# More context blocks before the loop, first layernorm later: a change of order in a fused cross-attention and expert kernel

## Chip, cores and metric

The kernel runs on one core of a Trainium2 chip. The metric is the device time of one execution in microseconds (us). Three executions of the kernel before gave a median of 1365.19 us (1365.08 to 1365.34).

## What is computed

A gated cross-attention layer, followed by a gated mixture of experts, for 64 batches of 256 tokens of width 256. The context has 64 x 77 rows.

```python
def attn(q_input, kv_input, Wq, Wkv, Wfc, fc_b, qn_w, kn_w):
    q = (q_input @ Wq).reshape(b, lq, 4, 64)
    k, v = split(kv_input @ Wkv)          # 4 heads of 64
    q, k = rms_norm(q, qn_w), rms_norm(k, kn_w)
    attn = softmax(einsum("bqhd,bkhd->bhqk", q, k) / 8)
    return (attn @ v).reshape(b, lq, 256) @ Wfc + fc_b

x = x + tanh(g_xattn) * attn(layernorm(x), ctx, ...)
x = x + tanh(g_ffn) * experts(layernorm(x), Wr, We)   # top 2 of 8, with a capacity
```

## The kernel before

The 64 batches are 32 pairs; one pair is 512 tokens, four tiles of 128. The context's 4928 rows are cut into 39 blocks of 128 rows. A block goes through this chain: PE transposes it (`ctx_transpose`), ACT and DVE copy its high and low part (`ctx_hi`, `ctx_lo`), PE multiplies it with Wkv (`kv`, six matmuls of 512 columns), ACT squares K (`k_sq`) and copies V (`v_nat`), DVE sums the squares (`k_ss`) and makes V's low part (`v_lo`), POOL raises to the power -1/2 (`k_ve`, `k_r`), DVE scales K in place (`k_scale`, which the trace shows as `k_sq<-bk..,k_r`), PE transposes K (`k_transpose`), ACT copies it (`kT_part`, `kT_sb`), and SP stores K and V to memory, from where each pair reads its own rows (`kd`, `vf`).

The order of the work is written out by hand, engine by engine, and every engine runs its own list in order. Three parts follow each other:

- `first_round(0, 1)`: constants and weights, the first `FILL_BLOCKS` = 10 blocks, layernorm, Q, scores and softmax of pair 0, layernorm of pair 1, attention of pair 0. The ten blocks take turns in PSUM banks: blocks 0 to 7 in four (D, E, M0, M1), blocks 8 and later in two (M0, M1), since D and E then hold scores. `kv` of a block waits until `kT_part` of the bank's former block is done (`kT_copied`). On ACT the call `contexts(i)` issues `ctx_hi(i+1)`, `kT_part(i-2)`, `kv(i)` in this order; one such call stands between the four exps of the softmax (`exps(f, t)`, tile t), but without new blocks from the tenth on, so only the K copies of blocks 8 and 9 are left there.
- `second_round(0, 1)`: the rest of pair 0's attention, its second layernorm and router, Q and softmax of pair 1, and one block.
- 32 steps of a loop. Step m runs the experts of pair m beside the second half of pair m+1 and the attention of pair m+2, sixteen slots each. One block belongs to a pair of the loop (`block_of(f)` = FILL_BLOCKS - 1 + f.n while that is under 39), so the last steps have no block.

SP issues all DMAs, in order too (`fill`, from line 526).

Of the kernel before, what the change touches and what calls it, by code (L numbers as in the profile page):

```python
# [44 lines left out]
CTX_HELD = 2 * LOAD  # L45
FILL_BLOCKS = 10
SPLIT_TERMS = ((0, 0), (0, 1), (1, 0))
# [44 lines left out]
def build(nc, x, ctx_in, g_xattn, g_ffn, Wq, Wkv, Wfc, fc_b, qn_w, kn_w, Wr, We, out):  # L92
    es = ExitStack()
    with es:  # L94
# [266 lines left out]
        TWO_BANKS, SCORE_BLOCK = 8, 10  # L361
        HI_AT = {1: 1, 3: 2, 4: 3}
        EXPERT_HI_AT = {5 + ep: (0, ep) for ep in range(E // 2)}

# [47 lines left out]
        def _(sp):  # L412
# [36 lines left out]

            load_weights([0])  # L450
            load(Pair(0, 0))
            load_ctx(0)
            with nc.allow_non_contiguous_dma("small one-time loads"):
# [101 lines left out]
        def _(pool):  # L555
# [100 lines left out]
            def first_round(f, g):  # L656

                ln1(f)
                for c in range(0, 4):
                    k_rsqrt(c)  # L660
                q_rsqrt(f, 0)
                k_rsqrt(4)
                q_rsqrt(f, 1)
                for c in range(5, FILL_BLOCKS):
                    k_rsqrt(c)
                ln1(g)
                for t in range(T):
                    normalise(f, t)
                for t in range(T):
                    make_xb(f, t)  # L670

            def second_round(p, f):

                q_rsqrt(f, 0)
                if block_of(f):
                    k_rsqrt(block_of(f))
                ln2(p)
                q_rsqrt(f, 1)
                for t in range(T):
                    make_xb(f, t)  # L680
                for t in range(T):
                    normalise(f, t)
# [12 lines left out]
        def _(act):  # L695
# [62 lines left out]

            def expert_hi(k, ep):
                act.wait_ge(stage_in[FRONT_WEIGHTS + k], 16)  # L760
                pair = slice(ep * 2 * D, (ep + 1) * 2 * D)
                nc.scalar.activation(we[:, 0, k, pair], stage[:, 1 - k, pair], ACT.Copy, scale=tanh_g[:, 1:2]
                                     ).then_inc(hi_ready, 1)

            def contexts(blocks):
                for i in blocks:
                    if i + 1 < FILL_BLOCKS:
                        ctx_hi(i + 1)
                    if i == 2:
                        act.wait_ge(setup_v, SETUP_V)  # L770
                    if 2 <= i < FILL_BLOCKS + 2:
                        kT_part(i - 2)
                    if i < FILL_BLOCKS:
                        kv(i)
                    if i in HI_AT:
                        weights_hi([HI_AT[i]])
                    if i in EXPERT_HI_AT:
                        expert_hi(*EXPERT_HI_AT[i])

# [141 lines left out]
            def first_round(f, g):  # L921
# [3 lines left out]
                gates()  # L925
                contexts(range(0, 1))
                ln1(f)
                contexts(range(1, 3))
                xT_part(f, 0)
# [20 lines left out]
            def second_round(p, f):  # L950
# [5 lines left out]
                if block_of(f):  # L956
                    kv(block_of(f))
                weights_hi([FRONT_WEIGHTS + 1])
                q(f, 1)
                q_part(f, 0)  # L960
                ln2(p)
                q_part(f, 1)
                if block_of(f):
                    kT_part(block_of(f))
                x2T_part(p, 0)
                x2T_part(p, 1)
# [23 lines left out]
        def _(dve):  # L990
# [25 lines left out]
            def expert_lo(k, ep):  # L1016

                dve.wait_ge(hi_ready, FRONT_WEIGHTS + (E // 2 if k else ep) + 1)
                pair = slice(ep * 2 * D, (ep + 1) * 2 * D)
# [76 lines left out]
            def contexts(blocks):  # L1096
                for i in blocks:
                    if i + 1 < FILL_BLOCKS:
                        ctx_lo(i + 1)
                    if 1 <= i < FILL_BLOCKS + 1:  # L1100
                        k_scale(i - 1)
                    if i < FILL_BLOCKS:
                        kv(i)
                    if i in HI_AT:
                        weights_lo([HI_AT[i]])
                    if i in EXPERT_HI_AT:
                        expert_lo(*EXPERT_HI_AT[i])

# [227 lines left out]
            def first_round(f, g):  # L1336

                ln1(f)
                weights_lo([0])
                ln1_shift(f)  # L1340
                ctx_lo(0)
                gated_constants()
                contexts(range(0, 3))
                xT_part(f, 0)
# [24 lines left out]
            def second_round(p, f):  # L1369
# [13 lines left out]
                q_mean(f, 1)  # L1383
                ln2_shift(p)
                expert_lo(1, 0)
                expert_lo(1, 1)
# [32 lines left out]
        def _(pe):  # L1419
# [40 lines left out]
            def kv(c):  # L1460
                rows, at = block_rows(c), c % 2
                if c == 0:
                    pe.wait_ge(stage_used, 1)
                pe.wait_ge(cT_lo, c + 1)
# [175 lines left out]
            def first_round(f, g):  # L1640

                for _ in range(17):
                    pe.matmul(bkA[:, 0:P], ident[:], ident[:], start=True, stop=True)
                ctx_transpose(0)
                contexts(range(0, 3))
                x_transpose(f)
# [24 lines left out]
            def second_round(p, f):  # L1671
# [8 lines left out]
                q_transpose(f, 0)  # L1680
                q_transpose(f, 1)
                if block_of(f):
                    k_transpose(block_of(f))
                x2_transpose(p, 0)
                x2_transpose(p, 1)
# [45 lines left out]
```

## Time and profile before

| what | value |
| --- | --- |
| median of three executions | 1365.19 us |
| the profiled execution's own time | 1365.19 us |
| its span | 1363.4 us |
| PE busy | 1328.2 us, 97% |
| PE weight loads (PEld) busy | 1122.5 us, 82% |
| DVE busy | 1002.9 us, 74% |
| ACT busy | 877.2 us, 64% |
| POOL busy | 769.3 us, 56% |

The profile cuts the span into 40 equal slices of 34 us, a digit for the busy tenths of each:

```profile
PE   7689999999999999999999999999999999999998
PEclk9889999999999999999999999999999999999999
```

PE is full from the fourth slice to the last but one; in the first three, which hold the first and second round, it is not, and the clock it was granted is below full there at times. In the timelines below, a row has the start in us, the time covered in us, engine, line, operation, output and inputs, shapes and count, and in brackets how long the engine was idle before it and who released it. Instructions of one row overlap a little: the start of the next tells the pace better than the duration.

### The profile page before, as it was taken

What the parts mean: (1) busy time and instruction counts of PE and PEld (TensorE: products, weight loads), DVE (VectorE), ACT (ScalarE), POOL (GpSimd) and SP (SyncE); (2) the same over time, 40 slices, a digit from 0 to 9 for tenths busy, and PEclk for the clock granted to TensorE, in tenths of its full rate; (3) what the DMA queues carried; (4) which work ended last, traced back from release to release, by engine and by line L of the source; (5) the groups of instructions that cost most, each with busy time, mean ns of one, the idle gap of its engine ahead of it and who ended that gap; (6) DMA issues with size and microseconds to landing.
All of it is one profiled execution on the core that took longest, in us unless ns stands there. A gap on an engine that the chain in (4) does not pass through costs nothing. (4 is left out here: it accounts for less than half of the span.)

```text
span 1363.4 us, 27023 instructions
## 1 busy us (share of the span) xinstructions
PE 1328.2 (97%) x7848; PEld 1122.5 (82%) x7848; DVE 1002.9 (74%) x2957; ACT 877.2 (64%) x2535; POOL 769.3 (56%) x993
## 2 busy tenths in 40 slices
PE   7689999999999999999999999999999999999998
PEld 6578888888888888888888888888888888888876
DVE  6677777777777777777777777777777787777763
ACT  5666765666766666776666776666676666666642
POOL 4345656555656555656655555655555655565644
PEclk9889999999999999999999999999999999999999
DMA  6411022111022111022111112211111211111100
GB/s 201 133 46 52 29 62 61 58 46 54 28 61 62 58 45 55 27 61 61 57 46 55 34 54 62 61 42 59 37 47 61 61 43 59 45 28 47 31 16 24
DMA packets 106835, 73.92 MB, mean 54 GB/s; under 512 B 67776, under 2 KB 85120, under 8 KB 106688
## 3 DMA queue, kind: packets, MB, share of 16 engines
q1 hardware_dynamic: 106688, 72.20, 17.7%
q8 instruction: 63, 1.03, 0.3%
q14 instruction: 84, 0.69, 0.2%
HBM read 40.25 MB, written 31.92 MB: 53 GB/s over the span
## 5 line engine op out<-in xcount | busy, mean ns | idle before, releaser
L381 PE MATMUL bkM<-we,x2T 128*128 128x512 f32 x3072 | 792.5, 401 | 0.9 <-DVE ctx_sb L1247 0.7
L381 PEld LDWEIGHTS bkM<-we,x2T 128*128 128x128 f32 x3072 | 552.4, 189 | 120.7 <-ACT a_out L842 8.1
L842 ACT ACTIVATE a_out<-bkM,gate 128x256 f32<-128x256 f32 x512 | 216.2, 479 | 155.2 <-PE bkM L381 153.9
L1247 DVE SCALAR_TENSOR_TENSOR ctx_sb<-bkM,gate,ctx_sb 128x256 f32<-128x256 f32 x384 | 184.6, 481 | 101.7 <-PE bkM L381 90.2
L623 POOL TENSOR_TENSOR a_sum<-a_sum,a_out 128x256 f32<-128x256 f32 x256 | 188.3, 736 | 118.5 <-ACT a_out L842 86.6
L610 POOL TENSOR_TENSOR probs<-probs,p_inv 128x308 f32<-128x308 f32 x128 | 89.6, 700 | 218.7 <-DVE p_inv L1140 218.7
L572 POOL TENSOR_TENSOR rstd<-ve,minus_half 128x4 f32<-128x4 f32 x64 | 65.1, 1017 | 141.2 <-DVE ve L1037 138.4
L572 POOL TENSOR_TENSOR q_r<-q_ve,minus_half 128x8 f32<-128x8 f32 x64 | 105.2, 1644 | 54.8 <-DVE q_ve L1125 54.7
L719 ACT ACTIVATE xn<-x_sb,shift,rstd 128x256 f32<-128x256 f32 x128 | 66.6, 591 | 80.4 <-DVE shift L1046 80.4
L628 POOL TENSOR_TENSOR ctx_sb<-a_sum,ctx_sb 128x256 f32<-128x256 f32 x128 | 94.6, 739 | 17.0
L803 ACT ACTIVATE probs<-bkA,s_bias,q_r 128x77 f32<-128x77 f32 x128 | 51.3, 411 | 74.0 <-DVE s_bias L1135 74.0
L623 POOL TENSOR_TENSOR a_sum<-a_out 128x256 f32<-128x256 f32 x128 | 94.8, 741 | 3.3 <-ACT a_out L842 3.3
L1116 DVE TENSOR_REDUCE q_ss<-q_sq 128x8 f32<-128x512 f32 x64 | 43.9, 686 | 71.1 <-ACT q_sq L788 71.1
L1247 DVE SCALAR_TENSOR_TENSOR ctx_sb<-bkM,gate,x 128x256 f32<-128x256 f32 x128 | 61.4, 479 | 44.4 <-PE bkM L381 44.2
L582 POOL TENSOR_TENSOR xb<-x_sb,bias_g 128x256 f32<-128x256 f32 x128 | 91.0, 733 | 0.0
L727 ACT ACTIVATE xn<-x,shift,rstd 128x256 f32<-128x256 f32 x128 | 66.6, 608 | 1.1 <-DVE shift L1046 1.1
L381 PEld LDWEIGHTS bkC<-pT,vf 128*128 128x128 f32 x384 | 47.5, 192 | 14.5 <-issue 14.5
L381 PE MATMUL bkC<-pT,vf 128*128 128x256 f32 x384 | 52.7, 288 | 2.6
L381 PE MATMUL bkF<-pT,vf 128*128 128x256 f32 x384 | 53.9, 291 | 0.6 <-issue 0.6
L803 ACT ACTIVATE probs<-bkE,s_bias,q_r 128x77 f32<-128x77 f32 x128 | 53.3, 482 | 0.0
L803 ACT ACTIVATE probs<-bkB,s_bias,q_r 128x77 f32<-128x77 f32 x128 | 51.9, 432 | 0.5 <-DVE s_bias L1135 0.4
L803 ACT ACTIVATE probs<-bkD,s_bias,q_r 128x77 f32<-128x77 f32 x128 | 52.2, 448 | 0.0
(197 smaller groups left out, 2573.3 us busy)
## 6 DMA issues: line engine op xcount, KB each, us to landing
x_sb<-in_x SPq DMA_DIRECT2D x32, 512.0 KB, 3.8
out<-ctx_sb SPq DMA_DIRECT2D x64, 256.0 KB, 2.2
v_rows<-v_nat SPq DMA_DIRECT2D x38, 256.0 KB, 2.3
kd<-kT_rows SPq DMA_DIRECT2D x128, 38.5 KB, 2.5
vf<-v_rows SPq DMA_DIRECT2D x128, 38.5 KB
kT_rows<-kT_sb SPq DMA_DIRECT2D x38, 128.0 KB, 2.1
ctx_late<-in_ctx SPq DMA_DIRECT2D x28, 128.0 KB, 3.7
stage<-in_L_ffn_We SPq DMA_DIRECT2D x2, 1024.0 KB, 6.4
```

What stands on the lines that cost most here:

```text
L381: mm = nc.tensor.matmul(out, l, r, start=(i == 0), stop=(i == len(terms) - 1))
L572: return nc.gpsimd.tensor_tensor(dst, src, minus_half[0:parts, 0:n], ALU.pow)
L582: nc.gpsimd.tensor_tensor(xb[:, t], x_sb[:, f.parity, t], bias_g[:], ALU.add).then_inc(xb_done.sem, 1)
L610: nc.gpsimd.tensor_tensor(pr, pr, p_inv[:, t].unsqueeze(2).to_broadcast([P, H, LK]), ALU.mult).then_inc(probs_done.sem, 1)
L623: nc.gpsimd.tensor_tensor(a, o[:, 0] if i == 1 else a, o[:, i], ALU.add).then_inc(a_summed.sem, 1)
L628: nc.gpsimd.tensor_tensor(y[:, t], a, acc_v[:, t], ALU.add).then_inc(y_done[t].sem, 1)
L719: nc.scalar.activation(xn1[:, t], x_sb[:, f.parity, t], ACT.Identity, scale=rstd1[:, t:t + 1], bias=shift1[:, t:t + 1]).then_inc(xn1_done. ...
L727: nc.scalar.activation(xn2[:, t], x1[:, p.parity, t], ACT.Identity, scale=rstd2[:, t:t + 1], bias=shift2[:, t:t + 1]).then_inc(xn2_done.se ...
L803: ins = nc.scalar.activation(probs[:, t, h * LK:(h + 1) * LK], s_bank[t][:, h * LK:(h + 1) * LK], ACT.Exp, scale=q_r[:, t, h:h + 1], bias= ...
L842: ins = nc.scalar.activation(a_out[:, t % 2, (e // 4) * 2 + i], bkM[1][:, i * D:(i + 1) * D], ACT.Copy, scale=gate[:, m.parity, t, e:e + 1])
L1116: nc.vector.tensor_reduce(q_ss[:, i * SUB * H:(i + 1) * SUB * H], q_sq[:, i].rearrange("p (g d) -> p g d", d=DH), AX.X, ALU.add).then_inc( ...
L1247: nc.vector.scalar_tensor_tensor(out=acc_v[:, t], in0=bkM[0][:, i * D:(i + 1) * D], scalar=gate[:, m.parity, t, e:e + 1], in1=src, op0=ALU ...
```

## The change

- `FILL_BLOCKS` goes from 10 to 13. Blocks 10, 11 and 12 are then made in the first round, between the exps of pair 0's softmax, and pair 1's block in the second round is 13. In the loop the last block (38) belongs to pair 26 and no longer to pair 29.
- The first layernorm of pair 0 is issued later: on DVE its statistics after blocks 0 and 1, and its shift after block 2; on ACT its four rows after block 2; on POOL its power after those of blocks 0 and 1.
- The high and low parts of the first half of the expert weights leave the calls of blocks 5 to 8; in the second round ACT makes both halves in a row, and DVE makes the low parts of both. The copies of Wfc and Wr move to blocks 6 and 7.
- In the second round POOL's power for the second layernorm (`ln2(p)`) goes ahead of that of Q and of the block. PE and ACT do the block's K between the two halves of Q.
- SP loads the first context rows before x, and makes one more load (of block 12) after that of blocks 8 to 11; PE waits for Wkv's low part one transpose earlier.

```diff
-FILL_BLOCKS = 10
+FILL_BLOCKS = 13
-        HI_AT = {1: 1, 3: 2, 4: 3}
-        EXPERT_HI_AT = {5 + ep: (0, ep) for ep in range(E // 2)}
+        HI_AT = {1: 1, 6: 2, 7: 3}
@@ SP
+            load_ctx(0)
             load(Pair(0, 0))
-            load_ctx(0)
@@ POOL, first_round
+                k_rsqrt(0)
+                k_rsqrt(1)
                 ln1(f)
-                for c in range(0, 4):
-                    k_rsqrt(c)
+                k_rsqrt(2)
+                k_rsqrt(3)
 ...
-                for c in range(5, FILL_BLOCKS):
+                for c in range(5, SCORE_BLOCK):
                     k_rsqrt(c)
                 ln1(g)
                 for t in range(T):
+                    if SCORE_BLOCK + t < FILL_BLOCKS:
+                        k_rsqrt(SCORE_BLOCK + t)
                     normalise(f, t)
@@ POOL, second_round
+                ln2(p)
                 q_rsqrt(f, 0)
                 if block_of(f):
                     k_rsqrt(block_of(f))
-                ln2(p)
                 q_rsqrt(f, 1)
@@ ACT, first_round and second_round
-                contexts(range(0, 1))
+                contexts(range(0, 3))
                 ln1(f)
-                contexts(range(1, 3))
 ...
-                weights_hi([FRONT_WEIGHTS + 1])
+                weights_hi([FRONT_WEIGHTS, FRONT_WEIGHTS + 1])
 ...
-                q_part(f, 1)
                 if block_of(f):
                     kT_part(block_of(f))
+                q_part(f, 1)
@@ DVE, first_round and second_round
-                ln1(f)
                 weights_lo([0])
-                ln1_shift(f)
                 ctx_lo(0)
                 gated_constants()
-                contexts(range(0, 3))
+                contexts(range(0, 2))
+                ln1(f)
+                contexts(range(2, 3))
+                ln1_shift(f)
 ...
+                for ep in range(E // 2):
+                    expert_lo(0, ep)
                 expert_lo(1, 0)
                 expert_lo(1, 1)
@@ PE
-                if c == 0:
-                    pe.wait_ge(stage_used, 1)
 ...
                 ctx_transpose(0)
+                pe.wait_ge(stage_used, 1)
 ...
                 q_transpose(f, 0)
-                q_transpose(f, 1)
                 if block_of(f):
                     k_transpose(block_of(f))
+                q_transpose(f, 1)
```

Three places show how the lists change. A row has the line, the operation, output and inputs, and how many stand together.

On ACT, around pair 0's softmax (`probs` is one tile's four exps; `xn` is pair 1's layernorm), before:

```order
L712 ACTIVATE v_nat<-bkM 128x256
L719 ACTIVATE xn<-x_sb,shift,rstd 128x256 x4
L803 ACTIVATE probs,p_sum<-bkA,s_bias,q_r 128x77 x4
L712 ACTIVATE kT_sb<-bkM,qk_w 128x256
L803 ACTIVATE probs,p_sum<-bkB,s_bias,q_r 128x77 x4
L712 ACTIVATE kT_sb<-bkM,qk_w 128x256
L803 ACTIVATE probs,p_sum<-bkD,s_bias,q_r 128x77 x4
L803 ACTIVATE probs,p_sum<-bkE,s_bias,q_r 128x77 x4
```

and now:

```order
L799 ACTIVATE probs,p_sum<-bkA,s_bias,q_r 128x77 x4
L716 ACTIVATE cT<-bkC 128x256
L716 ACTIVATE kT_sb<-bkM,qk_w 128x256
L749 ACTIVATE k_sq<-bkM 128x256
L716 ACTIVATE v_nat<-bkM 128x256
L799 ACTIVATE probs,p_sum<-bkB,s_bias,q_r 128x77 x4
L716 ACTIVATE cT<-bkF 128x256
L716 ACTIVATE kT_sb<-bkM,qk_w 128x256
L749 ACTIVATE k_sq<-bkM 128x256
L716 ACTIVATE v_nat<-bkM 128x256
L799 ACTIVATE probs,p_sum<-bkD,s_bias,q_r 128x77 x4
```

Between two tiles' exps there now stand a bank's K copy and, right behind it, two reads of the product that PE writes into the same bank.

On DVE, at the start of the first round (`stats` to `ve` are pair 0's layernorm statistics, `k_sq<-..k_r` is `k_scale`), before:

```order
L1030 BN_STATS stats<-x_sb 128x6 x4
L1034 BN_AGGR mv<-stats 128x2 x4
L1037 TENSOR_SCALAR ve<-mv 128x4
L1009 TENSOR_TENSOR wkv<-stage,wkv 128x1024
L1046 SCALAR_TENSOR_TENSOR shift<-mv,rstd 128x4
L1026 TENSOR_TENSOR cT<-bkF,cT 128x256
```

and now:

```order
L1086 TENSOR_TENSOR k_sq<-bkD,k_r 128x256
L1077 TENSOR_REDUCE k_ss<-k_sq 128x4
L1021 TENSOR_TENSOR v_nat<-bkE,v_nat 128x256
L1004 TENSOR_TENSOR wq<-stage,wq 128x512
L1025 BN_STATS stats<-x_sb 128x6 x4
L1029 BN_AGGR mv<-stats 128x2 x4
L1032 TENSOR_SCALAR ve<-mv 128x4
L1021 TENSOR_TENSOR cT<-bkC,cT 128x256
L1086 TENSOR_TENSOR k_sq<-bkE,k_r 128x256
L1077 TENSOR_REDUCE k_ss<-k_sq 128x4
L1021 TENSOR_TENSOR v_nat<-bkM,v_nat 128x256
L1041 SCALAR_TENSOR_TENSOR shift<-mv,rstd 128x4
```

The statistics were the first thing after the memory sets; they now stand behind the K of block 0 and the low part of Wq, and the shift behind block 2.

On POOL, in the second round (`rstd` is the second layernorm's power, `q_r` Q's, `k_ve` and `k_r` the block's), before:

```order
L572 TENSOR_TENSOR q_r<-q_ve,minus_half 128x8
L593 TENSOR_SCALAR k_ve<-k_ss 128x4
L572 TENSOR_TENSOR k_r<-k_ve,minus_half 128x4
L572 TENSOR_TENSOR rstd<-ve,minus_half 128x4
L572 TENSOR_TENSOR q_r<-q_ve,minus_half 128x8
```

and now:

```order
L572 TENSOR_TENSOR rstd<-ve,minus_half 128x4
L572 TENSOR_TENSOR q_r<-q_ve,minus_half 128x8
L593 TENSOR_SCALAR k_ve<-k_ss 128x4
L572 TENSOR_TENSOR k_r<-k_ve,minus_half 128x4
L572 TENSOR_TENSOR q_r<-q_ve,minus_half 128x8
```

The layernorm's power moved ahead of three others. DVE's list is unchanged there: `k_scale` of the block, Q's sums, then the second layernorm's shift.

## Rows read from the trace of the kernel before

**Rows 1.** The page's busy row of PE.

```profile
PE 1328.2 (97%) x7848; PEld 1122.5 (82%) x7848; DVE 1002.9 (74%) x2957; ACT 877.2 (64%) x2535; POOL 769.3 (56%) x993
```

**Rows 2.** PE timeline, late steps: the router's transposes, one row per step.

```profile
1131.60 0.42 PE L1571 MATMUL bkC<-ident,lgT 16*128 16x16 f32 x4
...
1172.30 0.42 PE L1571 MATMUL bkC<-ident,lgT 16*128 16x16 f32 x4
...
1213.45 0.41 PE L1571 MATMUL bkC<-ident,lgT 16*128 16x16 f32 x4
...
1252.50 0.42 PE L1571 MATMUL bkC<-ident,lgT 16*128 16x16 f32 x4
```

**Rows 3.** Timelines of DVE, POOL, ACT and PE, 6 to 20 us.

```profile
6.32 1.41 DVE L1030 BATCH_NORM_STATS2 stats<-x_sb 128x6 f32<-128x256 f32 x4 [2.30 <-DMA x_sb<-in_x]
...
18.14 0.68 DVE L1009 TENSOR_TENSOR wq<-stage,wq 128x512 fp32r<-128x512 f32 x1
...
8.34 1.02 POOL L572 TENSOR_TENSOR rstd<-ve,minus_half 128x4 f32<-128x4 f32 x1 [5.73 <-DVE ve L1037]
...
15.10 1.01 POOL L572 TENSOR_TENSOR k_r<-k_ve,minus_half 128x4 f32<-128x4 f32 x1
...
14.44 2.07 ACT L719 ACTIVATE xn<-x_sb,shift,rstd 128x256 f32<-128x256 f32 x4
...
17.81 1.64 PE L381 MATMUL bkM<-wkv,cT 128*128 128x512 f32 x6
19.29 0.60 PE L1496 MATMUL bkA<-ident,xn 128*128 128x128 f32 x4
```

**Rows 4.** Timelines of ACT and PE, 38 to 40 us: block 9 waits for its bank.

```profile
38.41 0.72 ACT L762 ACTIVATE we<-stage,tanh_g 128x512 fp32r<-128x512 f32 x1
39.02 0.47 ACT L712 ACTIVATE kT_sb<-bkM,qk_w 128x256 f32<-128x256 f32 x1
...
39.64 1.65 PE L381 MATMUL bkM<-wkv,cT 128*128 128x512 f32 x6 [1.59 <-ACT kT_sb L712]
```

**Rows 5.** Timelines of ACT, DVE and PE, 41 to 58 us: pair 0's softmax.

```profile
41.33 0.38 ACT L745 ACTIVATE k_sq<-bkM 128x256 f32<-128x256 f32 x1 [1.83 <-PE bkM L381]
...
47.63 0.40 ACT L803 ACTIVATE probs<-bkA,s_bias,q_r 128x77 f32<-128x77 f32 x1
...
49.20 0.47 ACT L712 ACTIVATE kT_sb<-bkM,qk_w 128x256 f32<-128x256 f32 x1
...
53.05 0.46 ACT L803 ACTIVATE probs<-bkE,s_bias,q_r 128x77 f32<-128x77 f32 x1
...
42.08 0.41 DVE L1026 TENSOR_TENSOR v_nat<-bkM,v_nat 128x256 fp32r<-128x256 f32 x1
...
45.87 0.47 DVE L1131 TENSOR_REDUCE s_max<-bkB 128x4 f32<-128x308 f32 x1
...
51.66 1.97 PE L1496 MATMUL bkM<-ident,xn 128*128 128x128 f32 x8 [5.22 <-ACT kT_sb L712]
...
56.36 1.65 PE L381 MATMUL bkF<-pT,vf 128*128 128x256 f32 x12
```

**Rows 6.** Busy by windows, PEclk the third number from the end; an attention product.

```profile
48.00:50.00 2.00, 0.00 (x0) 0.00 (x0) 0.63 (x3) 2.00 (x12) 0.41 (x1) 0.52 0.96 275
...
87.18 2.42 PE L381 MATMUL bkC<-pT,vf 128*128 128x256 f32 x12
```

**Rows 7.** Timelines of POOL, DVE and PE, 62 to 73 us: the second round.

```profile
62.71 1.65 POOL L572 TENSOR_TENSOR q_r<-q_ve,minus_half 128x8 f32<-128x8 f32 x1 [4.16 <-DVE q_ve L1125]
...
64.72 1.01 POOL L572 TENSOR_TENSOR k_r<-k_ve,minus_half 128x4 f32<-128x4 f32 x1
...
68.15 1.01 POOL L572 TENSOR_TENSOR rstd<-ve,minus_half 128x4 f32<-128x4 f32 x1 [2.41 <-DVE ve L1037]
...
67.97 0.42 DVE L1091 TENSOR_TENSOR k_sq<-bkD,k_r 128x256 f32<-128x256 f32 x1
...
71.51 0.73 PE L1554 MATMUL bkF<-ident,xn 128*128 128x128 f32 x4 [2.36 <-ACT xn L727]
```

More of the change, by code:

```diff
@@ L361, in build @@
         TWO_BANKS, SCORE_BLOCK = 8, 10
-        HI_AT = {1: 1, 3: 2, 4: 3}
-        EXPERT_HI_AT = {5 + ep: (0, ep) for ep in range(E // 2)}
+        HI_AT = {1: 1, 6: 2, 7: 3}
+        LN1_STATS, LN1_SHIFT, LN1_ROWS = 1, 2, 2
         def p_chunks(t):
@@ L757, in kT_part @@
                      scale=qk_w[:, 2:3]).then_inc(kT_copied, 1)
[L759 to L763, printed above, removed]
             def contexts(blocks):
@@ L770, in contexts @@
                         act.wait_ge(setup_v, SETUP_V)
-                    if 2 <= i < FILL_BLOCKS + 2:
+                    if i >= 2:
                         kT_part(i - 2)
@@ L776, in contexts @@
                         weights_hi([HI_AT[i]])
-                    if i in EXPERT_HI_AT:
-                        expert_hi(*EXPERT_HI_AT[i])
             def xT_part(f, k):
@@ L1016, in expert_lo @@
             def expert_lo(k, ep):
-                dve.wait_ge(hi_ready, FRONT_WEIGHTS + (E // 2 if k else ep) + 1)
+                dve.wait_ge(hi_ready, FRONT_WEIGHTS + k + 1)
                 pair = slice(ep * 2 * D, (ep + 1) * 2 * D)
@@ L1105, in contexts @@
                         weights_lo([HI_AT[i]])
-                    if i in EXPERT_HI_AT:
-                        expert_lo(*EXPERT_HI_AT[i])
             def xT_part(f, k):
```

## The prediction, made before the changed kernel ran

> **What bounds the kernel now.** I read the busy row and the slices first, then the timelines. PE is busy 97% of the span [rows 1], so in the loop PE is the bound, and any time by which the first and second round end later or earlier goes into the total one for one. In those rounds no engine is full: PE waits there for chains that pass through all engines, and the timelines show which wait ends last. Three of these waits matter here. Block 9's product on PE waits 1.59 us for ACT's K copy, which frees its bank [rows 4]. Pair 1's transposes wait 5.22 us for the last K copy, between the exps [rows 5]. The second layernorm's transposes wait 2.36 us [rows 7].
>
> **What the loop gives back.** Three steps lose their block. A step with a block takes 1172.30 - 1131.60 = 40.70 us, the first one without takes 1252.50 - 1213.45 = 39.05 us [rows 2]. That is 1.65 us, and between 1.5 and 2.1, since the last step with a (shorter) block took 41.15. Three steps: -5.0 us (-4.5 to -6.3).
>
> **First layernorm.** Before, its statistics ran at 6.32 us, when DVE had nothing else to do, and the power started 2.02 us later [rows 3]. Now they stand behind `k_scale` of block 0. That one needs `k_r` of block 0, done at 16.1 [rows 3]; before it came a little later, because ACT's four xn rows (2.07 us) lay ahead of block 2's copy. So block 0's K is ready at about 16.1 and PE can start block 2's product at 16.8 instead of 17.81: one us won. But then DVE does `k_scale`, two more rows at a pace of 0.33 each and Wq's low part (0.68, pace 0.60), so the statistics start at 16.1 + 0.33 x 3 + 0.60 = 17.7. Power from 19.7 to 20.7, shift at 20.8, xn from 21.0 to 23.05, pair 0's transposes at 23.2 instead of 19.29. PE has finished block 2 by 18.4 and everything on it stands behind these transposes, so it idles 4.8 us. From here PE is full in the kernel before, nothing absorbs the shift: +3.9 us. It could be 2.9 if I have the DVE queue one us too long, not more than 4.5. PE's clock may also fall in this idle time. It did fall to 0.52 in the softmax stretch [rows 6], where eight transposes of xn took 1.97 us [rows 5], against 0.60 for four at full clock [rows 3]. I take 0.9 (0 to 1.8).
>
> **Expert weights out of the block calls.** The 0.72 us piece at 38.41 stands right ahead of the K copy at 39.02 that releases PE at 39.64 [rows 4]; a like one stands ahead of block 8. Without them the copy is bound by PE's K transpose a little later. I take -0.8 (0 to -1.2, two times the pace of 0.61).
>
> **Three blocks between the exps.** This is the large term. Blocks 10, 11 and 12 use two banks, so block 10's product waits for block 8's K copy, and this copy stands on ACT behind tile 0's exps. Behind the copy, on the same queue, stand the reads of the product, and behind them tile 1's exps. So ACT waits for PE each time. One round, from one tile's exps to the next:
>
> - exps 1.57 (47.63 to 49.20 [rows 5]), high part of the next context block 0.27, K copy 0.47 and 0.15 until PE starts [rows 4]
> - product 1.65 [rows 4], 0.04 until ACT's k_sq (41.33 [rows 5])
> - 0.75 until V's low part on DVE (42.08 [rows 5]); this pace includes k_sq and V's copy
> - 0.33, then the row maximum, which stands behind it on DVE (0.47 [rows 5]), and the bias and the way to ACT, some 0.22
>
> That is 5.92 us, where before three tiles took 53.05 - 47.63 = 5.42 us together [rows 5]. Two rounds of 5.9 and 6.0 and one without a context copy, 5.7, are 17.6: +12.2. Then the tail. Before, 56.36 - 53.05 = 3.31 us passed from tile 3's exps to the first attention product. Now block 12's power stands on POOL behind tile 1's normalisation and is done 1.45 us after these exps start; `k_scale`, K transpose and K copy end at 3.0. Pair 1's transposes wait for this copy and start at 3.1. From them to the attention it was 4.70 us [rows 5], with 0.5 of a wait for probabilities that is gone: 7.3, so +4.0. Sum +16.2 (14.5 with a high clock in the tail, 18 at most).
>
> The clock comes on top. PE has then only four transposes between the scores and block 10's product. Before, it had as little to do ahead of the window in which the clock stood at 0.52, where it did nothing at all [rows 6]. An attention product with as many columns as a block's (12 x 256) took 2.42 us where the clock was at half for most of it [rows 6], against 1.65. Doubling would be +1.6, the row says +0.8. I take 1.0 for each of three: +3.0 (0 to 4.8). The Trainium skill (TensorE: Matmul & The Clock Gate, section "HAM oscillation — how this bites in real kernels") tells of short bursts with long waits between them, each of which starts at the low rate. This stretch will look like that, and the 0.52 of the row agrees; by that rule the three bursts are all slow, and by its opposite the sum is 3.0 lower, my second rival.
>
> **Second round.** POOL now does `rstd` first. It can't start before 68.15 [rows 7], because its input comes no sooner. Behind it stand Q's power (1.65) and the block's (`k_ve`, then 1.01 for `k_r`). DVE's `k_scale` waits for the last, and ahead of the second layernorm's shift DVE has this `k_scale`. It ran at 67.97; now it runs at 68.15 + 0.95 + 1.65 + 0.36 + 1.01 = 72.1 (0.95 is the pace of `rstd`; 0.36 is 64.72 - 62.71 - 1.65, for `k_ve` and the gaps [rows 7]). So the power that was put first is used later, and PE's transposes at 71.51 move by +4.15. Four more low parts of experts (0.75 each) follow on DVE, of which about 0.2 is not covered by the 2.2 us that DVE waited there. ACT's second high part, 2 us, fits into idle time it has. Sum +4.3 (2 to 4.8).
>
> **What I cost at nothing.** Context loaded before x: 0.4 us sooner, but the warm-up matmuls run until 8.6 us anyway. The wait for Wkv moved ahead of one transpose: the transpose takes 0.4 us out of a wait of 3. The order of K and Q transposes in the second round fills a PE wait of 0.7 us that is not last. SP's extra load waits for block 7's transpose, and behind it are the stores of V and K of blocks 5 and 3; ACT's copies need those slots some 2 us after they land. If this cover is gone it costs half a us.
>
> **Sum.** -5.0 + 3.9 + 0.9 - 0.8 + 16.2 + 3.0 + 4.3 = +22.5 us. The profiled execution took 1365.19 us, which is also the median, so 1387.7; I say 1387.5.
>
> **Rivals.**
> 1. *The three blocks sit in PE's idle time.* PE was idle for 5.22 us right before 51.66 [rows 5], and three products need 4.9. If the blocks ran there, and the rest of the reordering was neutral, only the -5.0 would be left: 1360.2, faster. Against it: block 10's bank is released by a copy behind tile 0's exps, which start at 47.63. It decides only if that copy were early. It also needs both layernorm delays to be hidden. 5%.
> 2. *The clock stays up.* PE's bursts are enough to hold it: without 0.9 and 3.0, 1383.7. For it: it did not fall in the 3 us after the warm-up. Against it: 0.52 [rows 6]. 17%.
> 3. *One of the two layernorm delays is covered.* If DVE's `k_scale` of the block, or the first statistics, find their inputs sooner than I have them, one delay of about 4 us is gone, perhaps with the clock: 1379 to 1383. 12%.
> 4. *All cancel*, by a first round that is better than I see: within 0.2%. 3%.
> 5. *A store or load is late too* (SP's queue, 16 small DMAs ahead of pair 0's scores): 1395 or more. 3%.
>
> **Numbers.** My forecast has 60%, with a range of its own from 1384 to 1392. 0.2% of the time (2.7 us) is about what a measurement of this kernel can tell from no change. Faster by more: 5%. Within: 3%. Slower by more: 92%. The range for 8 times in 10 goes from 1377 to 1394; it takes in rivals 2 and 3.
>
> **What would show each step.** In the profile after: pair 0's xn rows on ACT near 21 us and an idle time of nearly 5 us before its transposes on PE; the exps of tiles 0 and 1 about 6 us apart, ACT waiting for a product of 1.7 us or more in each gap, PE's clock at half near the products; the second layernorm's shift 4 us later after its power; loop steps 40.7 us long up to pair 26 and 39.05 behind. The forecast is wrong if the exps stay under 4 us apart, or if `k_scale` in the second round is not released by POOL after `rstd` and `q_r`.

## The result, and the profile after

The changed kernel takes 1390.45 us (median of four executions, 1389.95 to 1392.05), the kernel before took 1365.13 us beside it. The ratio is 1.019 (95% interval 1.0177 to 1.0203): 1.9% slower, 25.3 us, where the prediction said 22.5 more. The profiled execution of the changed kernel took 1392.79 us, the longest of all eleven that were timed, and 27.6 us more than that of before. The page of the changed kernel, its busy row and the first rows of its slices:

```profile
PE 1339.4 (96%) x7848; PEld 1130.1 (81%) x7848; DVE 1004.8 (72%) x2957; ACT 877.7 (63%) x2532; POOL 770.7 (55%) x993
...
PE   6569999999999999999999999999999999999998
...
PEclk8869999999999999999999999999999999999999
```

The number of PE's matmuls is the same as in [rows 1]. PE's busy time is 11 us longer with the same work, so some of it ran at a lower clock; the other 16 us are idle time. Both lie in the first three slices: 656 where 768 stood, and a clock of 886 where 988 stood. From the fourth slice on the digits are the same.

**Where the time came in.** The spans are 1390.8 and 1363.4 us, 27.4 us apart. Reading the same events in both timelines gives a ledger that adds up to this. Each row of the table is one stretch; the rows that its times come from are in the fences below and in [rows 3] and [rows 5].

| stretch | before, us | after, us | change | predicted |
| --- | --- | --- | --- | --- |
| start to pair 0's transposes on PE | 19.29 | 24.82 | +5.5 | +3.9 |
| from there to Q of pair 0 | 2.86 | 4.66 | +1.8 | +0.9 |
| from there to tile 0's exps | 25.48 | 24.47 | -1.0 | -0.8 |
| tile 0's exps to the first attention product | 8.73 | 29.48 | +20.8 | +19.2 |
| from there to the first context transpose of the loop | 34.47 | 39.38 | +4.9 | +4.3 |
| the rest, mostly the loop | 1272.57 | 1267.99 | -4.6 | -5.0 |

The rows of the kernel before that [rows 3] to [rows 7] do not have: Q of pair 0, the router's first product (the logits), pair 1's first attention product, and the first context transpose of the loop:

```profile
22.15 1.67 PE L381 MATMUL bkA<-wq,xT 128*128 128x256 f32 x12
...
74.51 1.48 PE L1563 MATMUL bkC<-x2T,wr 128*16 128x512 f32 x4 [0.39 <-DVE x2T L1026]
...
84.99 2.39 PE L381 MATMUL bkF<-pT,vf 128*128 128x256 f32 x12 [0.62 <-issue]
...
90.83 0.38 PE L1456 MATMUL bkE<-ident,ctx_late 128*128 128x128 f32 x2
```

The first stretch, PE's timeline of the changed kernel (start, time covered, engine, line, operation, output and inputs, shapes, count, and in brackets the idle time before and who ended it):

```profile
2.67 6.76 PE L1637 MATMUL bkA<-ident 128*128 128x128 f32 x34 [2.67 <-POOL upto L567]
...
12.66 2.79 PE L381 MATMUL bkD<-wkv,cT 128*128 128x512 f32 x6
...
24.82 1.12 PE L1490 MATMUL bkA<-ident,xn 128*128 128x128 f32 x4 [4.75 <-ACT xn L723]
...
27.30 2.34 PE L381 MATMUL bkM<-wkv,cT 128*128 128x512 f32 x6
29.48 1.59 PE L381 MATMUL bkA<-wq,xT 128*128 128x256 f32 x12
```

PE waits 4.75 us for the xn rows, as forecast (4.8), and behind the wait four transposes take 1.12 us and a product 2.34, where 0.60 and 1.64 stand in [rows 3]: the clock fell in that wait. Above it stands a row that the forecast had not reckoned with: block 0's product took 2.79 us.

The softmax of pair 0, timelines of ACT and PE of the changed kernel:

```profile
53.95 0.40 ACT L799 ACTIVATE probs<-bkA,s_bias,q_r 128x77 f32<-128x77 f32 x1
...
55.78 0.47 ACT L716 ACTIVATE kT_sb<-bkM,qk_w 128x256 f32<-128x256 f32 x1
59.34 0.38 ACT L749 ACTIVATE k_sq<-bkM 128x256 f32<-128x256 f32 x1 [3.08 <-PE bkM L381]
...
61.12 0.42 ACT L799 ACTIVATE probs<-bkB,s_bias,q_r 128x77 f32<-128x77 f32 x1 [1.13 <-DVE s_bias L1128]
...
68.62 0.42 ACT L799 ACTIVATE probs<-bkD,s_bias,q_r 128x77 f32<-128x77 f32 x1 [1.42 <-DVE s_bias L1128]
...
75.83 0.42 ACT L799 ACTIVATE probs<-bkE,s_bias,q_r 128x77 f32<-128x77 f32 x1 [1.42 <-DVE s_bias L1128]
...
56.40 2.90 PE L381 MATMUL bkM<-wkv,cT 128*128 128x512 f32 x6 [6.25 <-DVE cT L1021]
...
77.66 0.69 PE L1471 MATMUL bkM<-ident,k_sq 128*128 128x128 f32 x2 [3.52 <-DVE k_sq L1086]
...
83.43 1.62 PE L381 MATMUL bkF<-pT,vf 128*128 128x256 f32 x12
```

One round can be followed down the first four rows: exps, K copy at 55.78, 3.08 us of waiting for the product, k_sq, 1.13 us of waiting for DVE's row maximum, and the next exps. The rounds took 7.17, 7.50 and 7.21 us, 21.88 together, where [rows 5] has 5.42. The tail to the first attention product took 7.60 us instead of 3.31. Each of the three products (at 56.40, 63.60 and 70.82 us) took 2.90 us instead of 1.64. The clock stands beside it, windows of the changed kernel (PEclk is the third number from the end):

```profile
56.00:58.00 2.00, 1.60 (x4) 1.35 (x5) 0.68 (x2) 0.25 (x1) 0.00 (x0) 0.50 1.05 371
60.00:62.00 2.00, 0.00 (x0) 0.00 (x0) 1.05 (x4) 0.88 (x5) 1.20 (x2) 1.00 0.29 108
64.00:66.00 2.00, 2.00 (x6) 1.52 (x6) 0.00 (x0) 0.00 (x0) 0.00 (x0) 0.50 0.00 0
```

0.50 is 1.2 GHz of 2.4. The full clock of 60 to 62 us falls into a window in which PE does nothing (x0), and is gone when the next product comes.

The second round, timelines of POOL, DVE and PE of the changed kernel:

```profile
95.14 1.02 POOL L572 TENSOR_TENSOR rstd<-ve,minus_half 128x4 f32<-128x4 f32 x1 [13.28 <-DVE ve L1032]
...
102.58 4.06 POOL L582 TENSOR_TENSOR xb<-x_sb,bias_g 128x256 f32<-128x256 f32 x4
...
99.17 0.42 DVE L1086 TENSOR_TENSOR k_sq<-bkD,k_r 128x256 f32<-128x256 f32 x1 [4.11 <-POOL k_r L572]
...
100.30 0.15 DVE L1041 SCALAR_TENSOR_TENSOR shift<-mv,rstd 128x4 f32<-128x4 f32 x1
100.37 5.00 DVE L1015 SCALAR_TENSOR_TENSOR we<-stage,tanh_g,we 128x512 fp32r<-128x512 f32 x6
...
102.61 1.12 PE L1548 MATMUL bkF<-ident,xn 128*128 128x128 f32 x4 [1.42 <-ACT xn L731]
...
106.62 1.89 PE L1557 MATMUL bkC<-x2T,wr 128*16 128x512 f32 x4 [1.01 <-DVE x2T L1021]
...
118.50 1.65 PE L381 MATMUL bkF<-pT,vf 128*128 128x256 f32 x12 [0.62 <-issue]
...
122.81 0.38 PE L1452 MATMUL bkE<-ident,ctx_late 128*128 128x128 f32 x2
```

`rstd` is ready at 96.2 us, and its first reader, the shift, runs at 100.30: DVE stands 4.11 us before `k_scale`, which waits for the power that POOL now does last. That is the predicted step. The second is new: six low parts took 5.00 us, a pace of 0.83, while POOL's four xb rows took 4.06 us beside them. Two more differences behind the logits nearly cancel, and both are the clock. From the logits to pair 1's attention products it took 1.4 us longer (11.88, not 10.48), since pair 1's score products ran at half clock (1.23 us for four, not 0.69). Those attention products and what follows took 1.5 us less (4.31, not 5.84): here the kernel before was the one at half clock (2.39 us at 84.99 and 2.42 in [rows 6]), and the changed kernel took 1.65 and 1.58.

Late steps, PE timeline of the changed kernel, the router's transposes:

```profile
1082.22 0.42 PE L1565 MATMUL bkC<-ident,lgT 16*128 16x16 f32 x4
...
1123.38 0.41 PE L1565 MATMUL bkC<-ident,lgT 16*128 16x16 f32 x4
...
1162.52 0.41 PE L1565 MATMUL bkC<-ident,lgT 16*128 16x16 f32 x4
```

The step with the last block takes 41.16 us and the one behind it 39.14, as in [rows 2], but three steps sooner. The loop gives back what was expected of it.

### The profile page after: what moved, and what is told of

It reads as the page before. It is cut to its first block and busy times, and to the rows that moved or that the text cites. A ratio compares the mean times of both kernels' runs of the same rounds, so it can differ in the third digit from the quotient of the medians.

```text
span 1390.8 us, 27013 instructions
## 1 busy us (share of the span) xinstructions
PE 1339.4 (96%) x7848; PEld 1130.1 (81%) x7848; DVE 1004.8 (72%) x2957; ACT 877.7 (63%) x2532; POOL 770.7 (55%) x993
```

## The experiments

The ledger says where time went, not which edit sent it there, and two causes in it (clock, contention) are told only by how rows stand beside each other. So I undid or did alone one part at a time. The runs with ten blocks, with the blocks alone and with one layernorm edit undone shared a chip, where the kernel before took 1365.96 us; beside the reads, PE kept busy, xb and the first own version it took 1367.24, beside the last two 1365.59. Ratios are to the kernel before on the same chip. Differences to the changed kernel are those of the medians; by the ratios they come out up to 2 us apart from these.

**Ten blocks, all else changed**

```diff
-FILL_BLOCKS = 13
+FILL_BLOCKS = 10
-                    if i >= 2:
+                    if 2 <= i < FILL_BLOCKS + 2:
```

> The changed kernel with FILL_BLOCKS back at 10 and everything else of the change kept. Theory (the three blocks cost what ACT and PE wait for between the exps, each product at the half clock): the first attention product moves from 83.4 us back towards 62.7 (20.8 us less), the loop takes 4.6 us more, so 1390.5 - 20.8 + 4.6 = 1374.3 us, and the exps of pair 0 are 1.6 to 2.0 us apart. Rival (the late first layernorm carries most of the loss, and the blocks only fill the time that it leaves): less than 8 us come back, 1382 us or more.

Measured 1376.25 us (1375.40 to 1377.42), ratio 1.007 (1.0052 to 1.0089). Without the three blocks 14.2 us come back by the medians and 15.0 by the ratios, 1 to 2 us short of the 16.2 expected and well over the rival's 8. ACT's timeline:

```profile
52.80 0.40 ACT L799 ACTIVATE probs<-bkA,s_bias,q_r 128x77 f32<-128x77 f32 x1
...
58.23 0.45 ACT L799 ACTIVATE probs<-bkE,s_bias,q_r 128x77 f32<-128x77 f32 x1
```

5.43 us from tile 0 to tile 3, the 5.42 of [rows 5]. What is left, 10.3 us, is the rest of the change: by the ledger of its trace, mostly the two layernorms.

**The blocks alone, in the kernel before**

```diff
-FILL_BLOCKS = 10
+FILL_BLOCKS = 13
@@ POOL, first_round
-                for c in range(5, FILL_BLOCKS):
+                for c in range(5, SCORE_BLOCK):
                     k_rsqrt(c)
                 ln1(g)
                 for t in range(T):
+                    if SCORE_BLOCK + t < FILL_BLOCKS:
+                        k_rsqrt(SCORE_BLOCK + t)
                     normalise(f, t)
```

> The kernel before with the three blocks alone (FILL_BLOCKS 13, and their powers on POOL between the normalisations); layernorms and expert weights stay where they were. Theory: +20.8 us between the scores and the first attention product, -4.6 us in the loop, so 1365.1 + 16.2 = 1381.3 us, rounds of exps over 7 us apart. Rival (an effect that needs the rest of the change, such as a clock already lowered by the late layernorm): the rounds are 6 us or less apart and the sum under 1378 us.

Measured 1381.10 us (1380.73 to 1382.92), ratio 1.0109 (1.0093 to 1.0125): 15.1 us slower than before, as expected. The three products on PE, of which the first and the last stand here, are those of the changed kernel 6 us earlier, with the same waits and the same half speed:

```profile
50.15 2.90 PE L381 MATMUL bkM<-wkv,cT 128*128 128x512 f32 x6 [6.26 <-DVE cT L1028]
...
64.58 2.90 PE L381 MATMUL bkM<-wkv,cT 128*128 128x512 f32 x6 [4.01 <-ACT kT_sb L714]
...
77.20 1.71 PE L381 MATMUL bkF<-pT,vf 128*128 128x256 f32 x12
```

The 20.8 us by which the attention product is later (77.20 - 56.36, [rows 5]), less the loop's 5, are all of it within 1 us. This and the ten blocks add up: 15.1 + 10.3 = 25.4, measured 25.3 for the whole change. Within the 2 to 3 us that each interval leaves, the parts show no interaction.

**The order of the reads, in the changed kernel**

ACT reads a product only behind the next tile's exps, and DVE does the other row maxima ahead of the blocks:

```diff
                 for t in range(T):
                     exps(f, t)
-                    contexts(range(SCORE_BLOCK + t, SCORE_BLOCK + t + 1))
-                contexts(range(SCORE_BLOCK + T, FILL_BLOCKS + 2))
+                    c = SCORE_BLOCK + t - 1
+                    if t > 0:
+                        kv(c)
+                    if c + 2 < FILL_BLOCKS:
+                        ctx_hi(c + 2)
+                    kT_part(c - 1)
+                kT_part(FILL_BLOCKS - 1)
@@ DVE
+                for t in range(1, T):
+                    row_max(f, t)
+                contexts(range(SCORE_BLOCK, SCORE_BLOCK + 1))
                 for t in range(1, T):
-                    row_max(f, t)
                     contexts(range(SCORE_BLOCK + t, SCORE_BLOCK + t + 1))
```

> The changed kernel with the reads of blocks 10, 11 and 12 on ACT moved behind the next tile's exps, and pair 0's row maxima on DVE ahead of these blocks. Same work, same banks. Theory (ACT stands in its queue for a product that it has itself just released, 3.1 us each time and over 1 us more for DVE's row maximum): PE's products run beside exps, tile 3's exps start near 65 us instead of 75.8, the last K copy bounds the rest, and 6 to 8 us go: 1383 to 1385 us. Rival (the chain of two banks through POOL and DVE bounds the blocks, whatever ACT's order): less than 2 us.

Measured 1381.89 us (1381.26 to 1382.35), ratio 1.0111 (1.0096 to 1.0126): 8.6 us less than the changed kernel took, with the same thirteen blocks; in the trace, tile 0's exps to the first attention product take 21.20 us instead of 29.48. ACT's and PE's timelines:

```profile
57.55 0.38 ACT L749 ACTIVATE k_sq<-bkM 128x256 f32<-128x256 f32 x1 [1.49 <-PE bkM L381]
...
60.66 0.38 ACT L749 ACTIVATE k_sq<-bkM 128x256 f32<-128x256 f32 x1 [0.23 <-PE bkM L381]
...
54.61 2.90 PE L381 MATMUL bkM<-wkv,cT 128*128 128x512 f32 x6 [6.26 <-DVE cT L1026]
...
58.99 1.64 PE L381 MATMUL bkM<-wkv,cT 128*128 128x512 f32 x6 [0.79 <-ACT kT_sb L716]
...
61.83 1.64 PE L381 MATMUL bkM<-wkv,cT 128*128 128x512 f32 x6 [0.99 <-ACT kT_sb L716]
```

The waits of 3.08 us shrink to 1.49 and 0.23: it was the order of the lists, not the amount of work. Two lists were reordered at once. The k_sq waits are those of ACT's reads; the waits of 1.13 and 1.42 us for DVE's row maximum are gone too, and what each list is worth by itself was not tried. The two later products, which now wait less than 1 us, ran at full clock, so part of the gain is the clock's.

**PE kept busy.** Matmuls whose output nobody reads are put into PE's gaps, 50 in all:

```diff
+                    if SCORE_BLOCK <= i < FILL_BLOCKS:
+                        pe.wait_ge(cT_lo, i + 1)
+                        fill_idle(15 if i == SCORE_BLOCK else 8, (bkF, bkC)[i % 2])
 ...
+            def fill_idle(n, bank):
+                for _ in range(n):
+                    pe.matmul(bank[:, 0:P], ident[:], ident[:], start=True, stop=True)
```

> The changed kernel with 50 matmuls of the identity added on PE in four of the waits (11 ahead of pair 0's first transposes, 15 ahead of block 10's product, 8 each ahead of those of blocks 11 and 12 and of block 12's K transpose); their output is used nowhere. Theory (the products are slow since PE's clock is at 1.2 GHz after a wait): the products take 1.65 us instead of 2.90 and the transposes half, 1.8 + 3.75 + 1.5 us are saved, so 1383.5 us (1383 to 1386). Rival (the products are slow for another reason, such as DMA traffic or the shared banks, or the added matmuls delay the real ones): no change or up to 2 us longer.

Measured 1388.42 us (1385.64 to 1389.33), ratio 1.0155 (1.0138 to 1.0173). Neither side had it: 2.0 us came back by the medians, 4 by the ratios, not 7 and not none. PE's timeline says why:

```profile
49.67 3.51 PE L1491 MATMUL bkF<-ident 128*128 128x128 f32 x30
...
56.09 2.90 PE L381 MATMUL bkM<-wkv,cT 128*128 128x512 f32 x6 [2.91 <-DVE cT L1021]
...
63.29 1.64 PE L381 MATMUL bkM<-wkv,cT 128*128 128x512 f32 x6 [1.80 <-DVE cT L1021]
...
69.26 2.54 PE L381 MATMUL bkM<-wkv,cT 128*128 128x512 f32 x6 [2.32 <-ACT kT_sb L716]
```

I had sized the filling by the warm-up, where 17 such matmuls (34 records) took 6.16 us in the kernel before, 0.36 each, and so expected 15 of them to last 5.4 us. At full clock they took 0.23 each, 3.51 together, and left a gap of 2.91 us. The gap before block 10 was not closed and its product stayed at 2.90; behind the shorter gap of 1.80 us block 11's product took 1.64. Ahead of pair 0's transposes the filling left 2.31 us: the first four took 0.66 us, the next four 1.00 and block 3's product 2.53, so the clock fell there all the same. The k_sq that waits for block 11's product waited 1.82 us instead of 3.08: a slow product costs the round 1.26 us. More came back in the tail, where the eight xn transposes took 1.09 us instead of 1.97: tile 3's exps to the first attention product took 5.99 us, not 7.60. The whole stretch of the softmax took 26.27 us, 3.2 less. The Trainium skill (TensorE: Matmul & The Clock Gate, section "HAM oscillation — how this bites in real kernels") advises for a kernel whose short bursts alternate with waits to restructure the loop so that PE stays warm. The traces agree: the reordering above brought the full clock back for two of three products, the filling for one.

**First layernorm early, in the changed kernel**

```diff
@@ POOL; ACT and DVE likewise, as in the kernel before
+                ln1(f)
                 k_rsqrt(0)
                 k_rsqrt(1)
-                ln1(f)
```

> The changed kernel with the first layernorm put back to its early places on DVE, ACT and POOL. Theory: pair 0's transposes on PE start near 19.3 to 20 us instead of 23.5 to 24.8, and PE's 4.8 us of idle time and the low clock behind it go: 3.9 to 5.7 us less, so 1385 to 1386.6 us. Rival (PE is bound later by the K copies anyway, and an earlier start only lengthens those waits): under 2 us, 1388.5 or more.

Measured 1386.31 us (1385.06 to 1388.58), ratio 1.0146 (1.0129 to 1.0164), as expected: 4.1 us back. Tile 0's exps start at 48.39 us instead of 53.95. In this execution block 2's product took 2.91 us, behind a wait of 1.93 us and a K transpose, as in the kernel before, where it took 1.64. Pair 0's transposes started at 20.83 us, not by 20, so the clock can fall in the first 20 us in this order of work too.

**POOL's order in the second round put back**

```diff
-                ln2(p)
                 q_rsqrt(f, 0)
                 if block_of(f):
                     k_rsqrt(block_of(f))
+                ln2(p)
                 q_rsqrt(f, 1)
```

> The changed kernel with POOL's power of the second layernorm put back behind that of Q and of the block. Theory: DVE's scaling of K is released 4.1 us sooner, and the second layernorm's transposes on PE follow: 1390.5 - 4.1 = 1386.4 us, or 1386 with less time at the low clock. Rival (ACT's two expert copies and DVE's six low parts bound this stretch anyway): less than 1.5 us, 1389 or more.

Measured 1388.47 us (1387.45 to 1390.92), ratio 1.0163 (1.0146 to 1.018): 2.0 us back where I expected 4.1. The move itself did what it should. From the first attention product to the layernorm's transposes it was 15.30 us (97.39 - 82.09), as before (15.15), and not 19.18. But the logits came 4.49 us behind the transposes, not 3.00 as before. DVE's timeline:

```profile
95.14 5.48 DVE L1015 SCALAR_TENSOR_TENSOR we<-stage,tanh_g,we 128x512 fp32r<-128x512 f32 x6
```

Six low parts stand before the low part of x2T, and at a pace of 0.91 us, not 0.68, they are what ends last. That costs 0.5 us of the 3.9 won ahead of it. In the trace the stretch from the first attention product to the loop is 3.35 us shorter than in the changed kernel (36.03, not 39.38); the ratios say 2.8, the medians 2.0. What is missing between the trace and the medians is not located.

**Was it POOL that slowed them?** In the changed kernel, POOL's xb rows go behind the softmax's normalisation:

```diff
                 for t in range(T):
-                    make_xb(f, t)
-                for t in range(T):
                     normalise(f, t)
+                for t in range(T):
+                    make_xb(f, t)
```

> The changed kernel with POOL's four additions xb of pair 1 moved behind its four normalisations in the second round, so that they no longer run beside DVE's six low parts of the expert weights. Theory (the two engines slow each other where both work on SBUF alone: the six took 5.00 us instead of 4.1, the four additions 4.06 instead of 2.8): the six take 4.1 us again, x2T's low part starts 0.9 us sooner, the time falls by 0.5 to 1 us. Rival (the slower pieces come from ACT or DMA traffic): they still take 5 us and the time is the same.

Measured 1392.86 us (1392.35 to 1393.08), ratio 1.019 (1.0173 to 1.0207). DVE's and PE's timelines:

```profile
100.44 4.05 DVE L1015 SCALAR_TENSOR_TENSOR we<-stage,tanh_g,we 128x512 fp32r<-128x512 f32 x6
...
106.07 1.70 PE L1557 MATMUL bkC<-x2T,wr 128*16 128x512 f32 x4 [0.39 <-DVE x2T L1021]
...
117.23 2.54 PE L381 MATMUL bkF<-pT,vf 128*128 128x256 f32 x12 [1.08 <-issue]
```

The six low parts take 4.05 us instead of 5.00 and the logits start 0.55 us sooner. That the two engines hold each other up is shown. The total is no shorter, though: the ratio is that of the changed kernel. Pair 1's attention products, 10 us on, took 2.54 and 2.26 us, about as in the kernel before (2.39 and 2.42); in the changed kernel they took 1.65 and 1.58. What was gained went to the clock.

**A version that uses the idle time.** The reading of [rows 5] says that PE waits 5.22 us for the last K copy, and that any block whose reads do not stand between exps could go there. So the kernel before gets two more blocks: the reads of both their products stand in front of the exps, only bare K copies between them, and two probability transposes go ahead of pair 1's xn. DVE, POOL and PE follow the same order.

```diff
-FILL_BLOCKS = 10
+FILL_BLOCKS = 12
@@ ACT
-                contexts(range(6, SCORE_BLOCK))
+                contexts(range(6, SCORE_BLOCK + 1))
+                kT_part(9)
                 ln1(g)
-                for t in range(T):
-                    exps(f, t)
-                    contexts(range(SCORE_BLOCK + t, SCORE_BLOCK + t + 1))
-                contexts(range(SCORE_BLOCK + T, FILL_BLOCKS + 2))
+                kv(11)
+                exps(f, 0)
+                kT_part(10)
+                exps(f, 1)
+                kT_part(11)
+                exps(f, 2)
+                exps(f, 3)
```

> The kernel before with FILL_BLOCKS 12 and its two more blocks placed in waits: block 10's product right behind the scores, its reads on ACT ahead of pair 1's xn rows, block 11's reads right behind these, no read of a product between two tiles' exps; the reads of V (put_v) on SP after the stores of block 9, pair 1's transposes on PE behind those of two probability tiles. Theory: the first attention product moves from 56.4 to 57.5 us (at most 59), the loop saves 2 x 1.6, so 1363 us (1361.5 to 1365). Rival (K stores and loads on SP's queue hold the copies of blocks 8 and 9, and the two-bank chain is late again): the attention product is at 61 us or later and the time 1366 us or more.

Measured 1369.01 us (1367.31 to 1370.97), ratio 1.0021 (1.0011 to 1.003): the rival. ACT's timeline, and SP's:

```profile
56.27 0.47 ACT L714 ACTIVATE kT_sb<-bkM,qk_w 128x256 f32<-128x256 f32 x1 [3.89 <-DMA kT_rows<-kT_sb]
...
49.38 0.41 SPq L431 DMA_DIRECT2D stage<-in_L_ffn_We  x1
...
51.70 0.53 SPq L478 DMA_DIRECT2D kT_rows<-kT_sb  x1
```

A K copy waits 3.89 us for its slot, which an earlier store has to empty. The first K store behind the weights was issued at 51.70, behind twelve loads of V rows and a megabyte of expert weights. So SP's list was put in order of need:

```diff
+                store_kT(8)
+                put_v(Pair(0, 0))
+                store_kT(9)
+                store_v(10)
+                store_v(11)
+                load_late(block_of(Pair(0, 1)))
+                store_kT(10)
+                load_weights([len(weights) - 1])
+                store_kT(11)
```

> The same as c1_two_blocks_early, but on SP block 8's K store comes ahead of the reads of V, and the 1 MB load of the expert weights' second half comes behind the stores of blocks 8 to 10. Theory (ACT's copy of block 11's K waited 3.9 us for the landing of block 8's store, which was issued behind that load): the wait is gone, the first attention product moves from 61.5 to 57.5 us, and the time is 3.5 to 4 us under c1's, that is 1.5 to 2.5 us (0.1 to 0.2%) under the kernel before. Rival (another transfer, V's reads or the late expert load, takes its place): at most 1.5 us less than c1.

Measured 1363.29 us (1360.74 to 1364.36), ratio 0.9975 (0.9964 to 0.9987): 2.3 us or 0.25% faster than the kernel before (0.13 to 0.36%), as expected, and so faster than both kernels. The exps are 1.6 to 1.9 us apart again (49.12, 51.04, 52.97, 54.53), 1.5 us later than before (47.63), with two more blocks done.

Last, two expert pieces were moved from the calls that free banks into ACT's wait for block 10's product:

```diff
-        EXPERT_HI_AT = {5 + ep: (0, ep) for ep in range(E // 2)}
+        EXPERT_HI_AT = {5 + ep: (0, ep) for ep in range(2)}
@@ ACT
+                kT_part(8)
+                expert_hi(0, 2)
+                expert_hi(0, 3)
+                kv(10)
```

> c2_stores_first with two of the four expert pieces moved on ACT from blocks 7 and 8 into its wait for block 10's product, and their low parts on DVE behind block 11. Theory (the piece of 0.72 us ahead of a K copy holds back PE's next product): blocks 8 and 9 start 0.5 and 0.8 us sooner, 0.8 us less than c2. Rival (the low parts between the inverses delay the normalisation and eat it): no difference to c2 or up to 0.5 us more.

Measured 1362.97 us (1361.73 to 1364.25), ratio 0.9978 (0.997 to 0.9987): not to be told from the one before. Blocks 8 and 9 did start earlier (35.57 and 38.68 us instead of 36.39 and 40.12) and so did the first attention product (56.48, not 57.91). Then PE's timeline has, in the second round,

```profile
84.82 2.90 PE L381 MATMUL bkF<-pT,vf 128*128 128x256 f32 x12 [0.81 <-issue]
```

where the kernel without this edit has 1.65. As with POOL's xb rows, time gained early was mostly paid out again at a lower clock: of the 1.4 us, 0.4 is left at the first context transpose of the loop (91.86 us, not 92.28).

## Why the prediction was right, and where it was off

The time, 1390.45, lies in the forecast's own range, and the sign of every term held. The forecast, 1387.5, was 3 us too low, and every step but one, the expert weights', missed to the low side. Step by step:

- **Three blocks between the exps (+16.2, clock +3.0; measured +20.8).** The mechanism is as written: k_sq waits for the product in each round, and the exps wait for DVE's row maximum. The rounds without the clock are 21.88 - 3 x 1.26 = 18.1 us, said 17.6; the tail 7.60, said 7.3. The clock was this step's term mis-sized most, 3.8 us and not 3.0: 1.26 for each product and not 1.0, since all three ran wholly at half clock. The 2.42 us row of [rows 6], by which I had tempered it, lies between 1.58 and 2.90: that product did not run wholly at half clock, these did.
- **First layernorm (+3.9; measured +5.5).** Six traces have this order. In three, those with ten blocks, with the reads moved and with POOL's order put back, the transposes start at 23.50, 22.90 and 23.20 us; the forecast was 23.2. In the other three, the changed kernel, PE kept busy and xb behind the softmax, they start at 24.82, 24.75 and 24.88, beyond the forecast's bound of +4.5. In the profiled execution of the changed kernel, block 0's product ran at half clock (2.79 us, not 1.64) and the warm-up ended 0.6 us later. Both lie on the chain to `k_scale`, whose input `k_r` was ready at 17.7 and not 16.1. In the other two, block 0's product took 2.76 and 2.82 us, and in the first three 1.65 to 1.67. So the order costs what was said, and a slower warm-up and first product, which the forecast did not reckon with, add 1.3 to 2.0 us in some executions. That may be why the ledger's 27.4 us are 2.1 more than the medians' 25.3; the other executions have no trace.
- **The clock behind that wait (+0.9; measured +1.8, and 1.9 to 2.2 in those three kernels).** Mis-sized by half, and at or beyond the end of its range (0 to 1.8): I charged the transposes and left out block 3's product behind them (2.34 us, not 1.64).
- **Expert weights out of the block calls (-0.8; measured -1.0).** Nearly right in size; read from the ledger, not tried by itself.
- **Second round (+4.3; measured +4.9).** POOL's order cost 4.0 us up to the transposes (19.18 - 15.15), said 4.15. The failed term is "four more low parts, of which about 0.2 is not covered": transposes to logits took 4.01 us and not 3.00. The experiment with xb behind the softmax gives 0.6 of this 1.0 to POOL's rows beside them (3.38 us). The other 0.4 is the clock: with the blocks alone, which leaves the second round as before, the transposes ran at half clock (1.11 us for four, not 0.73) and it took 3.39. So the four added low parts cost nothing until POOL worked beside them (by the forecast's own figures, four times 0.75 less 2.2, it would have been 0.8 and not 0.2). Behind the logits, +1.4 and -1.5 us of clock cancel, none of it in the forecast; that the sum came out so close is in part luck.
- **The loop (-5.0; measured -4.6).** Right.
- **Costed at nothing.** Context before x, Wkv's wait and SP's extra load added no wait in the trace. PE now waits 2.68 us for Wkv ahead of a transpose and not 2.96 us for cT behind it, and block 0's product starts 3.40 us after the first context transpose (12.66 - 9.26) where it was 3.55 (12.22 - 8.67).

Of the rivals, the second (the clock stays up) is refuted by three products of 2.90 us. The third (a layernorm delay covered) is refuted by waits of 4.75 and 4.11 us. The first (blocks sit in PE's idle time) fell as put, but it named a real reserve. With both products ahead of the exps (at 44.02 and 46.89 us) and only bare K copies between them, two more blocks fit into PE's idle time between the scores and pair 1's transposes, the softmax moves by 1.5 us, and the kernel gets 0.25% faster.

## What to carry to other kernels

When a piece of work is put into a gap of a busy chain, look at where its readers stand in the in-order lists, not at whether its engine is idle: three products of 1.64 us into 5.2 us of idle PE cost 20.8 us, since each put a wait for PE in front of the next exps on ACT and DVE, and ran at half clock. A value computed first is used no sooner if what stands before its reader waits for what is now computed last. In a stretch where PE comes and goes, price each burst at both clock levels, and do not book a gain of a microsecond there until the total shows it.

## What the runs showed of the hardware that I had not expected

- DVE and POOL hold each other up. DVE's low part (two inputs, 512 columns) takes 745 ns alone and up to 1221 ns beside POOL's xb; the xb row takes 731 ns in the loop and 1141 ns (median) beside DVE's low parts. In the run with xb elsewhere all eight low parts took 742 to 744 ns. The Trainium skill (SBUF — State Buffer, section "SBUF: two separate sides") gives the reason: GpSimd and a VectorE instruction with two SBUF inputs take one port pair in turns, each for a whole instruction. The trace agrees in that both lose, 0.95 us on six low parts and 1.3 us on four xb rows. They lose less than whole turns would cost: a low part and an xb row would then take 1.37 us together (0.68 + 0.69, their paces alone), and the xb rows started 1.1 us apart (102.6 to 105.9 us, three steps). So here the two overlap in part.
- The warm-up's 34 records took 5.44 to 6.80 us in the profiled executions of twelve kernels, and block 0's product behind them 1.64 to 2.82 us. The warm-up alone moves the start of the pipeline by over a microsecond (the first context transpose starts at 8.01 to 9.30 us).
- The length of the wait before a burst does not tell its clock. A wait of 1.80 us left a product at full clock (1.64 us), one of 2.91 us was followed by half (2.90 us). But block 0's product behind a wait of 2.96 us took 1.64 us in the kernel before and in both versions with two blocks whose expert pieces stayed in place, 2.09 us with the blocks alone and 2.22 us with the expert pieces moved, and attention products behind 0.6 to 1.1 us took 1.65 us in some traces and 2.39 to 2.90 in others. What decides it stays open here.
